# Attention, two spline MLPs and a gated convolution block on one core: output weights joined in column pairs, x normalised on ScalarE, folds between the first queries, and the MLP begun inside the drain of the attention

## The chip, the core and the metric

The kernel runs on one core of a Trainium2 chip. The metric is device time in microseconds of one execution. A core has five engines that run their own instruction streams and meet only at semaphores: TensorE (PE; its weight loads are shown as PEld), VectorE (DVE), ScalarE (ACT), GpSimd (POOL) and SyncE (SP), whose queue here issues nearly all DMAs. Each engine takes its instructions in the order in which the program lists them, so an instruction that waits holds up all that stand behind it on its engine.

## What is computed

The input is x, 8 batches of 256 tokens by 256 features, float32. Four residual blocks follow each other, each on a layer norm without weights:

```python
x = x + attention(layernorm(x))   # 16 heads, latents of 192 (queries) and 64 (keys and values), rope
x = x + ffn(layernorm(x))         # silu(x Wg) * (x Wu), then Wd; 1024 wide
x = x + conv_block(layernorm(x))  # 512 wide: ((x Wx) * D) * silu(x Wz), then Wout
x = x + ffn(layernorm(x))         # the same weights again
```

In the attention, `q_latent = LN(x wa_q)` and `kv_latent = LN(x wa_kv)` carry weights and offsets; queries, keys and values are products of them with per-head matrices; the scores are scaled by 1/sqrt(192), a softmax over 256 keys follows, and the heads' outputs go through `o_w`. The MLP weights are not given as matrices: each of the 1024 x 256 entries is a cubic spline through 2033 control points.

## The kernel before, in words

**Folds.** Per-head key matrices are multiplied into the query matrices, and per-head value matrices into the output matrices, so that keys and values stay in the 64-wide latent. `values_weights` prepares `wv_s` for that: two multiplies and a subtraction on POOL (L1169, L1172, L1175) and a sum on DVE (L862). `join_output(s)` multiplies the value and output matrices of the two heads 2s and 2s+1 on TensorE (L306) into bank O, partitions 0 to 63 only, side by side in columns. `output_weights(s)` on ACT copies them out, rounded, into the two halves of `Bo_hi`, and on DVE subtracts to `Bo_lo`.

**Precision.** Each product of two float32 matrices is done as three products of rounded (hi) and rest (lo) parts (`f32r_matmul3`, L77 to L79). So each value computed takes a copy on ACT (hi), a subtraction on DVE (lo), and only then a product: `split_x`, `split_k`, `split_q`, `us_split` / `us_rest`, `q_turned`, `unit_hi` / `unit_lo`, `split_mx`.

**Steps.** The attention is a software pipeline of 64 steps, n = 8b + s: batch b of 8, step s of 8, in each of which two heads are worked on. The order in a step is written out by hand, one `step(n)` for each engine. In step n TensorE does the row scores of step n+1 (two halves, `row_scores`, bank S1, for the row maxima on DVE, `maxima`), a query product for later (`query`, LEAD = 4 ahead, bank Q), on even n the values of two steps (`values`, bank U), the scores by key (`key_scores`), a transpose of queries (`turn_query`), and on odd n the output of a pair of steps (`output`, bank O, L77 with `Bo` and `Us`). The row maxima go by DMA into a spare row of `QT_hi`. `exps` on ACT makes E. A query needs its rope: two multiplies on DVE (`rope`, L893 and L895), one sum on POOL (`rope_sum`, L1137, through the one buffer `rtmp`).

**Softmax sums.** Values and sums of E come out of one product. `u_copy` (ACT) copies them to `usum`, a DMA spreads the sums over partitions (`sums_in`), DVE inverts them (`inverse`, L876), DMAs take them to memory and back to all partitions (`inverses_out`, `inverses_spread`, tile rB), POOL multiplies (`normalise`, L1142), ACT and DVE split (`us_split`, `us_rest`, tiles `Us_hi`, `Us_lo`), and TensorE does `output`. On DVE, `us_rest` and `inverse` stand behind both maxima and rope in an odd step. After a batch's four outputs `residual` (DVE) adds bank O to X.

**Front end.** Batches 1 and 2 are prepared in batch 0, batch b+2 within batch b: `x_stats`, `x_aggregate` (DVE), `x_rsqrt` (POOL), `x_norm` (DVE, L796, two instructions a batch, tile xn), `turn_x`, `latents` (TensorE), `z_stats`, `z_norm` (DVE), `z_affine` (POOL), `turn_k`, `turn_q` into bank F. POOL also adds up the spline weights (`tap_sum`, L1182, 5 a batch), from `tap_products` on ACT; ACT's product m waits until product m-1 has been added. `units_at(n)` puts the 12 transposes of spline weights into the last steps and the drain.

**Drain and MLP.** After step 63 the last values, sums and outputs follow (steps 64 to 68), and then `chunks`: for each of three blocks and each of four chunks of 512 tokens, columns j of 128: gate and up products (`inner`, banks mG and mUP), `down` two columns behind (bank mO, which lies on U and O). The layer norm of the next chunk runs beside them.

## Time and profile before

| | |
|---|---|
| device time, median of 3 runs | 859.97 us (858.02 to 862.34) |
| the profiled execution | 858.12 us |
| span of its instructions | 856.3 us |
| mean granted clock of TensorE in it | 0.98 of full |
| busy: PE, DVE, ACT, POOL | 90%, 54%, 42%, 29% |

The profile is of one execution on the hardware. Times are microseconds from the beginning of its span. L12 is line 12 of the kernel. A row of the timeline has the start, the time taken, the engine, the line, the operation, the tiles written and read with their shapes, how often it was repeated, and in brackets the idle time of the engine before it and what ended that. PE is TensorE's matmuls, whose ends are modelled; a gap in them is idle time. The granted clock is a share of TensorE's full clock of 2.4 GHz; its other level is 1.2 GHz.

### The profile page before, as it was taken

What the parts mean: (1) busy time and instruction counts of PE and PEld (TensorE: products, weight loads), DVE (VectorE), ACT (ScalarE), POOL (GpSimd) and SP (SyncE); (2) the same over time, 40 slices, a digit from 0 to 9 for tenths busy, and PEclk for the clock granted to TensorE, in tenths of its full rate; (3) what the DMA queues carried; (4) which work ended last, traced back from release to release, by engine and by line L of the source; (5) the groups of instructions that cost most, each with busy time, mean ns of one, the idle gap of its engine ahead of it and who ended that gap; (6) DMA issues with size and microseconds to landing.
All of it is one profiled execution on the core that took longest, in us unless ns stands there. A gap on an engine that the chain in (4) does not pass through costs nothing.

```text
span 856.3 us, 12768 instructions
## 1 busy us (share of the span) xinstructions
PE 772.2 (90%) x4320; PEld 614.4 (72%) x4320; DVE 458.3 (54%) x1020; ACT 358.8 (42%) x724; POOL 244.2 (29%) x241
## 2 busy tenths in 40 slices
PE   8657688989989898999986789999999999999997
PEld 8543466667667676666764578888878888888886
DVE  3564566666656656656565343453556565355333
ACT  2333436546554654745563432323323333232322
POOL 5444255545454554544452010000000100000000
PEclk9998899999999999999999889999999999999999
DMA  9400031131212113131221130000000000000000
GB/s 295 148 1 8 7 83 14 27 82 22 74 27 59 36 27 81 15 82 26 47 50 26 42 125 1 1 0 0 1 1 1 1 0 1 1 25 9 16 25 25
DMA packets 64536, 32.41 MB, mean 38 GB/s; under 512 B 49632, under 2 KB 57440, under 8 KB 64224
## 3 DMA queue, kind: packets, MB, share of 16 engines
q1 hardware_dynamic: 64336, 31.37, 14.0%
q8 instruction: 31, 0.51, 0.2%
q10 hardware_dynamic: 144, 0.33, 0.1%
q14 instruction: 25, 0.20, 0.1%
HBM read 26.03 MB, written 2.23 MB: 33 GB/s over the span
## 4 chain that ended last, share of the span: by engine, by line
PE 69%; DVE 14%; issue 7%; ACT 4%; DMA 3%; SPq 2%; POOL 1%; DVEq 0%; ACTq 0%; POOLq 0%
PE ps L77 19%; PE ps L78 17%; PE ps L79 17%; PE ps L399 6%; PE ps L273 3%; PE ps L376 3%; DVE Us_lo L771 3%; DVE negmax L869 2%; DVE Qt L893 1%; DVE rtmp L895 1%; DMA wqb_s<-in_wqb 1%; ACT E L636 1%; PE ps L357 1%; PE ps L356 1%; DVE QT_lo L771 1%
## 5 line engine op out<-in xcount | busy, mean ns | idle before, releaser
L869 DVE TENSOR_REDUCE negmax<-ps 128x2 fp32r<-128x512 f32 x128 | 88.2, 689 | 105.5 <-PE ps L376 102.3
L1030 DVE SCALAR_TENSOR_TENSOR htmp<-ps,silu 128x512 f32<-128x512 f32 x64 | 44.3, 692 | 141.2 <-PE ps L79 131.3
L593 ACT ACTIVATE H_hi<-htmp 128x512 fp32r<-128x512 f32 x80 | 50.6, 632 | 127.4 <-DVE htmp L1030 127.4
L1221 POOL TENSOR_TENSOR mrstd<-mvare,half 128x4 f32<-128x4 f32 x12 | 16.0, 1330 | 276.9 <-DVE mvare L1007 276.9
L736 ACT ACTIVATE silu<-ps 128x512 f32<-128x512 f32 x80 | 47.9, 598 | 109.1 <-PE ps L79 109.1
L1137 POOL TENSOR_TENSOR Qt<-Qt,rtmp 128x256 f32<-128x256 f32 x64 | 55.4, 866 | 129.7 <-DVE rtmp L895 129.7
L1182 POOL TENSOR_TENSOR rows_s<-rows_s,sprod 128x768 f32<-128x768 f32 x40 | 75.0, 1875 | 8.6 <-ACT sprod L593 8.6
L77 PE MATMUL ps<-Bo_hi,Us_hi 128*128 128x256 f32 x128 | 41.0, 320 | 35.8 <-DVE Us_lo L771 35.8
L376 PE MATMUL ps<-kT_hi,QT_hi 128*128 128x256 f32 x256 | 58.1, 309 | 16.5 <-DVE negmax L869 13.9
L636 ACT ACTIVATE E<-ps 128x512 f32<-128x512 f32 x128 | 70.6, 589 | 5.1 <-PE ps L79 3.3
L79 PE MATMUL ps<-Wd_hi,H_lo 128*128 128x256 f32 x256 | 72.4, 283 | 0.0
L78 PE MATMUL ps<-Wd_lo,H_hi 128*128 128x256 f32 x256 | 72.4, 283 | 0.0
L77 PE MATMUL ps<-Wd_hi,H_hi 128*128 128x256 f32 x256 | 72.2, 282 | 0.0
L399 PE MATMUL ps<-E,zkn 128*64 128x512 f32 x256 | 65.3, 633 | 0.0
L376 PEld LDWEIGHTS ps<-kT_hi,QT_hi 128*128 128x128 f32 x256 | 41.2, 193 | 32.8 <-issue 21.8
L593 ACT ACTIVATE Qt<-ps 128x256 f32<-128x256 f32 x64 | 24.6, 384 | 94.3 <-PE ps L357 93.5
L77 PEld LDWEIGHTS ps<-Bo_hi,Us_hi 128*128 128x128 f32 x128 | 25.6, 200 | 43.9 <-DVE Us_lo L771 43.9
L771 DVE TENSOR_TENSOR H_lo<-htmp,H_hi 128x512 fp32r<-128x512 f32 x80 | 54.7, 683 | 0.1
L77 PE MATMUL ps<-QT_hi,kT_hi 128*128 128x512 f32 x128 | 54.0, 422 | 0.7 <-DMA QT_hi<-negmax 0.7
L593 ACT ACTIVATE sprod<-basis_s,ctrl_s 128x256 f32<-128x256 f32 x120 | 51.9, 500 | 2.5 <-POOL rows_s L1182 2.4
L1142 POOL TENSOR_TENSOR usum<-usum,rB 128x512 f32<-128x512 f32 x32 | 41.1, 1286 | 38.9 <-DMA rB<-rdram 38.9
L77 PE MATMUL ps<-xT_hi,Wg_hi 128*128 128x512 f32 (+1 forms) x128 | 52.0, 406 | 0.0
(165 smaller groups left out, 2003.4 us busy)
## 6 DMA issues: line engine op xcount, KB each, us to landing
rB<-rdram SPq DMA_DIRECT2D x64, 128.0 KB, 2.9
basis_s<-in_basis SPq DMA_DIRECT2D x8, 768.0 KB, 4.9
QT_hi<-negmax SPq DMA_DIRECT2D x256, 0.5 KB, 2.0
Wn<-rows_s SPq DMA_DIRECT2D x8, 384.0 KB, 3.2
wo_s<-in_wo SPq DMA_DIRECT2D x1, 2048.0 KB, 16.1
out_x<-X SPq DMA_DIRECT2D x4, 512.0 KB, 2.9
wqb_s<-in_wqb SPq DMA_DIRECT2D x2, 768.0 KB, 9.4
X<-in_x SPq DMA_DIRECT2D x1, 1536.0 KB, 19.8
```

The costliest lines, as they stand in the source:

```text
L77: pe.matmul(out, lhsT=hi, rhs=whi, start=first, stop=False, skip_group_check=True)
L78: pe.matmul(out, lhsT=hi, rhs=wlo, start=False, stop=False, skip_group_check=True)
L79: return pe.matmul(out, lhsT=lo, rhs=whi, start=False, stop=last, skip_group_check=True)
L376: last = pe.matmul(S1[:, j * SEQ:(j + 1) * SEQ], lhsT=QT[0][:, 2 * s + j, i * P:(i + 1) * P], rhs=kT[0][:, b % 2, :], start=True, stop=True)
L399: last = pe.matmul(U[j * KVL:(j + 1) * KVL, :], lhsT=zkn[:, (m // 4) % 3, k, 0:KVL], rhs=E[:, m % 2, k, j, :, :].rearrange("p e q -> p (e ...
L593: return act.activation(dst, src, ACT.Copy, **kw)
L636: act.activation(E[:, m % 2, k, :, n % 2, :], ST[k].rearrange("p (j q) -> p j q", j=2), ACT.Exp, scale=SCALE) \
L736: act.activation(silu[:, j % 2, :], mG[:, j % 2, :], ACT.Silu).then_inc(silu_done, 1)
L771: return dve.tensor_tensor(dst, src, hi.bitcast(F32), ALU.subtract)
L869: dve.tensor_reduce(negmax[:, n % 2, i, :], S1.rearrange("p (j k) -> p j k", k=SEQ), AX.X, ALU.max, negate=True).then_inc(max_done, 1)
L1137: pool.tensor_tensor(dst, dst, rtmp[:], ALU.add).then_inc(qtok_done, 1)
L1182: pool.tensor_tensor(rows_s[:], rows_s[:], sprod[:], ALU.add).then_inc(tap_add, 1)
```

## The change

- **Joins in column pairs.** `join_output(r)` now takes four heads, in steps 0 to 3, last in the step: head 4r + 2a + j goes to partitions 64j to 64j+63 and columns 256a on. One 128x512 copy on ACT and one subtraction on DVE read the bank back, in the middle of the next step. Eight joins become four.
- **x normalised by ACT.** `x_norm` moves from DVE to ACT as an Identity activation with scale `rstd` and bias `nbias` = -mean * rstd; `negm` is made on DVE, the multiply on POOL behind the power. Adding EPS becomes a `tensor_tensor` with a constant tile.
- **Folds between the first queries.** POOL's three folds of the value weights move from step 0 to behind the first three `rope_sum`s; DVE's sum of them moves from step 1 to ahead of the first maximum. The first four queries alternate between banks Q and U (`rope_mul` of one query earlier is enough), and the first `turn_q` goes to ST0 with one wait less.
- **Sums inverted behind the maximum.** On DVE `us_rest` goes from behind rope to before the second maximum, and `inverse` to just behind it, before rope; on ACT `us_split` goes before `q_nope`.
- **MLP begun in the drain.** The loops of steps end at 64. In step 64 `turn_mx` and `split_mx` go ahead of the spline units; output 30 is last. Output 31 and its split go into the MLP's first chunk: `output(31)` after up of j = 2, and at j = 3 the two down products that j = 2 and 3 had each had one of. The gates of j = 0 and 1 wait for the units they use (2, 11), up for all 12.

```diff
@@ TensorE
-                for j in range(2):
-                    last = pe.matmul(O[0:KVL, j * HID:(j + 1) * HID], lhsT=wv_s[:, 2 * s + j, :],
-                                     rhs=wo_s[:, 2 * s + j, :], start=True, stop=True)
+                for a in range(2):
+                    for j in range(2):
+                        h = 4 * r + 2 * a + j
+                        last = pe.matmul(O[j * KVL:(j + 1) * KVL, a * HID:(a + 1) * HID], lhsT=wv_s[:, h, :],
+                                         rhs=wo_s[:, h, :], start=True, stop=True)
...
-                t.need(pe, rope_mul, 8, dq)
+                t.need(pe, rope_mul, 8, dq if dq >= LEAD or t.b > 0 else dq - 1)
...
-                if 1 <= n < 1 + PAIRS // 2:
-                    join_output(2 * (n - 1))
...
-                if 1 <= n < 1 + PAIRS // 2:
-                    join_output(2 * (n - 1) + 1)
+                if n < PAIRS // 2:
+                    join_output(n)
...
+                if n == LAST:
+                    turn_mx(Step(0, 0), 0)
                 for u in units_at(n):
                     turn_unit(u)
                 if n == LAST:
-                    pe.wait_ge(exp_done, 2 * LAST)
-                    turn_mx(Step(0, 0), 0)
+                    output(GROUPS - 2)
...
+                    if first and j == 2:
+                        output(GROUPS - 1)
+                    elif first and j == 3:
+                        pe.wait_ge(u_copied, GROUPS)
+                        pe.wait_ge(x_added, NB)
+                        for f in range(2):
+                            down(t, nf, m, 2 + f, f, Wc_, False)
...
             for q in range(LEAD):
-                query(t0, q)
+                if q == 1:
+                    pe.wait_ge(wq_lo, 4)
+                query(t0, q, (Q, U)[q % 2])
@@ ScalarE
+            def x_norm(t, dj):
+                t.need(act, xrstd_done, 1, dj + 1)
+                t.need(act, z_done, 2, 2 * dj)
+                for i in range(TT):
+                    last = act.activation(xn[:, i, :], X[:, bass.ds((t.b + dj) * TT * HID + i * HID, HID)], ACT.Identity,
+                                          bias=nbias[:, i:i + 1], scale=rstd[:, i:i + 1])
+                last.then_inc(xn_done, 1)
...
-                for j in range(2):
-                    last = copy(Bo[0][j * KVL:(j + 1) * KVL, s, :], O[0:KVL, j * HID:(j + 1) * HID])
-                last.then_inc(bo_hi, 1)
+                copy(Bo[0][:, 2 * s:2 * s + 2, :].rearrange("p a o -> p (a o)"), O).then_inc(bo_hi, 1)
...
+                if 1 <= n <= PAIRS // 2:
+                    output_weights(n - 1)
...
+                if n % 2 == 1 and 0 <= (n - 5) // 2 < GROUPS - 2:
+                    us_split((n - 5) // 2)
                 if n + LEAD < LAST:
                     q_nope(t, s + LEAD)
...
+                if s == 2 and b >= 1 and b + 2 < NB:
+                    x_norm(t, 2)
                 if s < TAPS and n < LAST:
                     tap_products(t, s)
@@ VectorE
-                dve.tensor_scalar(vare[:], mv[:, :, 1], EPS, None, ALU.add).then_inc(xvar_done, 1)
+                dve.tensor_tensor(negm[:], zero[:, 0:TT], mv[:, :, 0], ALU.subtract)
+                dve.tensor_tensor(vare[:], mv[:, :, 1], eps[:, 0:TT], ALU.add).then_inc(xvar_done, 1)
...
                     q_turned(t, s + 2)
+                if n % 2 == 1 and 0 <= (n - 5) // 2 < GROUPS - 2:
+                    us_rest((n - 5) // 2)
...
                 elif n + 1 < LAST:
                     maxima(n + 1, 1)
+                if n % 2 == 1 and 0 <= (n - 3) // 2 < GROUPS - 1:
+                    inverse((n - 3) // 2)
+                if 1 <= n <= PAIRS // 2:
+                    output_weights(n - 1)
...
                     if j > 0 or k > 0 or least > 0:
                         h_split(t, nf, m, j)
+                    if k == 0 and least == 0 and j == 1:
+                        us_rest(GROUPS - 1)
+                    if k == 0 and least == 0 and j == 2:
+                        residual(NB - 1)
...
                 if 1 <= q <= 2:
                     q_turned(t0, q - 1)
+            values_weights()
             for i in range(TT):
                 maxima(0, i)
@@ GpSimd
-                pool.tensor_tensor(rstd[:], vare[:], half[:, 0:TT], ALU.pow).then_inc(xrstd_done, 1)
+                pool.tensor_tensor(rstd[:], vare[:], half[:, 0:TT], ALU.pow).then_inc(xpow_done, 1)
+                t.need(pool, xpow_done, 1, dj + 1)
+                pool.tensor_tensor(nbias[:], negm[:], rstd[:], ALU.mult).then_inc(xrstd_done, 1)
...
             for q in range(LEAD):
                 rope_sum(t0, q)
+                if q < 3:
+                    values_weights(q)
```

## Rows read from the trace of the kernel before

**Rows 1.** The profile page: busy time and share of each engine.

```profile
PE 772.2 (90%) x4320; PEld 614.4 (72%) x4320; DVE 458.3 (54%) x1020; ACT 358.8 (42%) x724; POOL 244.2 (29%) x241
```

**Rows 2.** By stretch: busy PE, PEld, DVE, ACT, POOL; granted clock, DMA share, GB/s.

```profile
37.30:102.99 65.69, 42.52 (x171) 26.09 (x172) 35.64 (x79) 23.40 (x55) 24.89 (x24) 0.87 0.05 5
...
122.20:477.33 355.13, 316.87 (x1729) 229.40 (x1727) 215.75 (x509) 196.31 (x430) 173.67 (x165) 1.00 0.20 46
477.33:498.82 21.49, 13.99 (x72) 11.90 (x73) 6.07 (x14) 6.99 (x15) 2.53 (x2) 0.75 0.15 43
498.82:856.30 357.48, 352.88 (x2025) 308.24 (x2024) 173.17 (x344) 110.23 (x182) 14.94 (x11) 1.00 0.04 14
```

**Rows 3.** Timeline of steps 0 and 1: start, us, engine, line, tiles.

```profile
37.34 0.72 POOL L1137 TENSOR_TENSOR Qt<-Qt,rtmp 128x256 f32<-128x256 f32 x1 [1.95 <-DVE rtmp L895]
...
43.13 2.35 POOL L1169 TENSOR_TENSOR wvb<-wv_s,lnbs 128x1024 f32<-128x1024 f32 x1
43.54 4.51 DVE L796 TENSOR_SCALAR xn<-X,mv,rstd 128x256 f32<-128x256 f32 x2
...
47.98 1.87 POOL L1175 TENSOR_TENSOR wv_s<-wv_s 128x1008 f32<-128x1008 f32 x1
...
53.11 1.21 DVE L862 TENSOR_REDUCE wv_s<-wvb 128x16 f32<-128x1024 f32 x1
```

**Rows 4.** TensorE's timeline in steps 1 to 4, rows with a long wait.

```profile
48.11 1.12 PE L273 MATMUL ps<-ident,xn 128*128 128x128 f32 x4 [4.15 <-DVE xn L796]
...
63.27 0.47 PE L376 MATMUL ps<-kT_hi,QT_hi 128*128 128x256 f32 x2 [1.74 <-DVE negmax L869]
...
92.20 0.79 PE L77 MATMUL ps<-Wq_hi,ql_hi 128*128 128x512 f32 x1 [2.62 <-DVE ql L771]
```

**Rows 5.** Groups of instructions from 37.3 to 108 us, by form.

```profile
L306 PE MATMUL ps<-wo_s,wv_s 128*64 128x256 f32 x32 | 9.5, 425 | 12.1 <-DVE Bo_lo L771 10.9 <-DVE wv_s L862 1.2
...
L771 DVE TENSOR_TENSOR Bo_lo<-ps,Bo_hi 64x256 fp32r<-64x256 f32 x16 | 6.7, 416 | 19.3 <-ACT Bo_hi L593 19.2
...
L593 ACT ACTIVATE sprod<-basis_s,ctrl_s 128x256 f32<-128x256 f32 x15 | 6.5, 498 | 2.4 <-POOL rows_s L1182 2.4
```

**Rows 6.** TensorE's timeline in the first queries.

```profile
31.93 0.50 PE L77 MATMUL ps<-Wq_hi,ql_hi 128*128 128x512 f32 x1 [0.83 <-DVE rtmp L895]
```

**Rows 7.** Waits of TensorE from 108 to 470 us: sum, times, longest.

```profile
PE ps L77 <- DVE Us_lo L771: 26.1, 29, 1.4
PE ps L376 <- DVE negmax L869: 9.2, 9, 2.2
PE ps L376 <- ACT QT_hi L593: 2.1, 1, 2.1
```

**Rows 8.** Timeline of the odd steps of one batch, around output().

```profile
236.53 0.39 PE L77 MATMUL ps<-Bo_hi,Us_hi 128*128 128x256 f32 x1 [1.40 <-DVE Us_lo L771]
...
248.97 0.39 PE L77 MATMUL ps<-Bo_hi,Us_hi 128*128 128x256 f32 x1 [1.12 <-DVE Us_lo L771]
...
254.77 1.29 POOL L1142 TENSOR_TENSOR usum<-usum,rB 128x512 f32<-128x512 f32 x1
...
258.69 0.62 ACT L593 ACTIVATE Us_hi<-usum 128x512 fp32r<-128x512 f32 x1
...
261.04 0.38 PE L77 MATMUL ps<-Bo_hi,Us_hi 128*128 128x256 f32 x1 [0.62 <-DVE Us_lo L771]
...
273.57 0.39 PE L77 MATMUL ps<-Bo_hi,Us_hi 128*128 128x256 f32 x1 [0.97 <-DVE Us_lo L771]
```

**Rows 9.** Tile Us_lo: duration ns min/median/max, first and last start, form.

```profile
L771 DVE TENSOR_TENSOR Us_lo<-usum,Us_hi x32: 680/685/1949, 107.6 to 495.3; 128x512 fp32r<-128x512 f32 x32
```

**Rows 10.** Timeline of the drain.

```profile
488.39 0.58 PE L77 MATMUL ps<-Bo_hi,Us_hi 128*128 128x256 f32 x1 [2.72 <-DVE Us_lo L771]
...
496.10 0.58 PE L77 MATMUL ps<-Bo_hi,Us_hi 128*128 128x256 f32 x1 [4.78 <-DVE Us_lo L771]
...
498.82 0.63 PE L77 MATMUL ps<-xT_hi,Wg_hi 128*128 128x512 f32 x1
```

168 lines of the change are left out of this document (80 added, 88 removed).

## The prediction

> **What bounds the kernel now.** I read the page first, to see which engine sets the time, then a table of stretches cut at the stages, then the waits of TensorE, then the timeline around its longest ones. TensorE is busy for 90% of the span and no other engine for over 54% [rows 1]. So only TensorE's idle time and time at a low clock can be won; its instructions stay the same in number (16 heads are still joined, each output group is still computed). The stretches [rows 2] say where these are. From 498.82 us (the MLP) it is busy 352.88 of 357.48 us at full clock: nothing to win but an earlier start. Steps 0 to 4 (37.30 to 102.99) hold 65.69 us with 42.52 busy, at a mean clock of 0.87. The middle (122.20 to 477.33) has 316.87 busy of 355.13, at full clock. The drain, 21.49 us, has 13.99 busy at 0.75. Idle time is thus 23.2 us at the start, 38.3 in the middle, 7.5 in the drain. I cost the edits by stage.
>
> **Ahead of step 0.** Queries take two banks in turn (Q and U), so query q no longer waits for rope of query q-1; that wait is 0.83 us each time [rows 6], three times, and turn_q into ST0 skips one wait for split_k of about as much. Together some 3.3 us could be won. But POOL now does the three folds of the value weights between its four rope sums: 2.35, about 2.35 and 1.87 us, 6.6 in all [rows 3]. rope(q) still waits for the sum of q-1, since rtmp is one buffer. Counting POOL in order (sum 0.72 [rows 3], fold, sum, fold, sum, fold, sum), the third sum ends some 0.7 us earlier than before, and the last fold about 2 us after that. Then DVE reduces wvb (1.21 us [rows 3]) ahead of maxima(0, 0), which waits behind it. Row scores of step 0 sit behind that maximum. I count step 0 as beginning 1.0 us later. Bounds: 2.5 later (the whole fold in series with nothing won) to 2 earlier.
>
> **Steps 0 to 4.** What goes:
> - x_norm on DVE took 4.51 us for two instructions while POOL ran folds [rows 3]; TensorE waited 4.15 us for it [rows 4]. On ACT it should cost what ACT's 128x256 copy with a scale costs, 0.498 us [rows 5], about 0.9 for two. The added multiply of two columns on POOL costs between nothing and a whole rope sum's 0.72 us [rows 3]; I take 0.3, as it is far smaller than that. Neither reaches TensorE in step 1, whose turn_x comes behind the 2.2 us of join 0.
> - The eight joins, each through one bank with two short copies on ACT and DVE, made TensorE wait 12.1 us (10.9 on Bo_lo, 1.2 on the fold) [rows 5]. Now four joins stand last in their steps, and the bank is read back in the middle of the next step, by one 128x512 copy on each engine, so the wait should be nil. The matmuls, 9.5 us [rows 5], stay.
> - Of two further waits, 1.74 us for a maximum behind Bo_lo and 2.62 for split_q [rows 4], the first goes whole and 0.7 of the second, 2.4 us.
> - Clock: at 0.87 over 42.52 busy us some 5.5 us are lost; fewer long gaps should give back 3.
>
> What comes: exps(2) still hangs on tap_products(2), which waits for POOL's first tap sum, and that stands behind z_affine of x tile pair 1 on POOL. TensorE gets there sooner, so in step 3 it should wait about 3 us for the second row scores, whose q_turned stands behind exps(2) on ACT. In sum 4.15 + 12.1 + 2.4 + 3 - 3 - 1.0 = **17.7 us** by the beginning of step 5. Bounds: 10 (the clock gives nothing and 4 to 5 us of waits come back) to 21 (that 3 us gap is not there).
>
> **The middle.** It repeats every 50.7 us (seven batches in 355.13 us [rows 2]). In odd steps TensorE waits for Us_lo, because on DVE us_rest stands behind both maxima and rope: 1.40, 1.12, 0.62 and 0.97 us, 4.11 per batch [rows 8]; 26.1 us for 29 outputs [rows 7]. The change puts us_split before q_nope on ACT, and us_rest before the second maximum on DVE. Us_lo then ends before TensorE arrives in all four. What is queued behind us_rest (0.69 us) is the second maximum, inverse and rope. Row scores of the next step need that maximum and its query needs rope; by count of DVE's queue rope ends 0.1 to 0.5 us before TensorE needs it, so this is near.
> x_norm is the cost on ACT: 0.9 us in step 2 of a batch, ahead of tap_products and exps, and step 3 begins on ACT with q_turned, for which TensorE's second row scores wait. I count a new wait of 0.75 us there and 0.2 in step 4, where the residual on DVE is followed by the first maximum. Net 4.11 - 0.95 = 3.16 per batch for batches 1 to 5, 15.8 us. The other outputs of the 29 make 26.1 - 5 x 4.11 = 5.5 us; 4.5 of it goes (in the last batch the spline units keep DVE late). The waits of 2.0 to 2.2 us for negmax in the last steps, most of the 9.2 us, stay [rows 7]. The inverse ahead of rope frees the sync queue 0.6 to 0.9 us sooner for the load of the taps, behind which stands the one wait of 2.1 for QT_hi [rows 7]: 0.9. In sum **21.2 us**. Bounds: 9 (half the waits return elsewhere) to 28 (all 26.1 and the 2.1 go, ACT's addition hidden).
>
> A row bears on the placing of us_rest: Us_lo took 685 ns as a rule and 1949 once [rows 9], and x_norm 4.51 for two while POOL was busy [rows 3], so DVE can be held up by an operation of POOL. The Trainium skill, SBUF — State Buffer, section "SBUF: two separate sides", says that the shared pair of ports is an exclusive lock, taken also by a DVE operation with two SBUF inputs against a GpSimd operation that reads SBUF, and held for the whole instruction. By that rule us_rest, moved to where a tap sum may run, could cost more than before; that is a rival below. On the time lines of the kernel before, each tap sum on POOL begins at the end of an odd step or the start of the next, and by my count ends 0.5 us before us_rest begins in step 3 and 0.8 before it in step 5; in steps 1 and 7 none runs. I count no collision.
>
> **The drain.** Output 31 waited 4.78 us for Us_lo behind a sum that goes through memory and back, and output 30 waited 2.72 [rows 10]; the MLP began at 498.82. Now output 31 stands after the third gate and up of the MLP, down goes on from the fourth, and only output 30 is in the way. Us_lo for it still waits for the copies of units 9 to 11, so it begins at 488.5 on the old time line, takes 2.72 us at the low clock as output 31 did (498.82 - 496.10 [rows 10]), and the MLP begins at 491.2. Output 31 is then put in at full clock, half of that, 1.4 us: 498.82 - 491.2 - 1.4 = **6.2 us**. Its chain (ready at about 496.2) is covered by three gate and up pairs, which end at about 500.6; without the cover it would cost up to 4.8 again. Bounds: 2 to 9 (the clock's lost time is part of it).
>
> The added constants, negm, and tensor_tensor of 2 to 4 columns for adding EPS are counted at nothing: they lie in DVE's idle time, and one that lost its cover would cost some tenths of a us in steps 1 and 7.
>
> **Sum.** 17.7 + 21.2 + 6.2 = 45.1 us. The profiled execution took 858.12 (span 856.3 and 1.8 around it), so 813.0. The median of the runs, 859.97, is 1.85 above the profiled one: 814.9, say **815**.
>
> **Rivals.**
> - Middle waits turn into others (chance 0.22). DVE's rope or maximum, or ACT with x_norm, comes late for the shorter step; or by the locking rule us_rest meets the tap sum in steps 3 and 5. For it: margins of 0.1 to 0.8 us. Against: DVE is idle 39% of the middle [rows 2]. A collision costs 1.949 - 0.685 = 1.26 us [rows 9], twice in a batch 2.5 of the 3.2 won; over five batches some 12 us stay away: 827.
> - The start gives only 8 us (0.10): POOL's chain of z_affine, sums and taps holds steps 1 to 4, and gaps leave the clock low, 825. For it: POOL is in every long chain there.
> - Nothing in sight (0.02): TensorE was busier than the modelled ends of its matmuls say, 857.
> - Slower (0.03). us_rest stands ahead of the second maximum, so a late normalised sum (POOL after three DMAs) now stops DVE, the row maxima and all TensorE's scores, where before it stopped only the output. The sum ends at 256.06 and is used at 258.69 [rows 8], 2.6 us later; it decides once the sum comes over 2.6 + 1.6 us later, as 45 us over 29 outputs is 1.6 each. With 3 us each, 29 x 1.4 more: 900. Against: the inverse also comes earlier.
> - The forecast (0.63), own range 807 to 823.
>
> Range, 8 in 10: 806 to 831, which takes in the first two rivals; both ends of all bounds together would be 802 and 839. A measurement of this kernel tells some 0.5% (4.3 us) from no change. Faster by over that 0.95, within 0.02, slower 0.03.
>
> **What the profile after would show.** No wait of TensorE for xn or Bo_lo before step 5, and step 5 beginning near 85 us. L77's wait for Us_lo under 5 us in the middle; a batch of 47.6 us instead of 50.7; a new short wait for QT_hi in step 3. Us_lo rows of 1.2 us and over in steps 3 and 5 would be the collision. Gate matmuls of the MLP ahead of the last output, and output 31 at 0.12 us a matmul. From its beginning the MLP should last 357.5 us and 1.4. Most in danger are the 1.0 us ahead of step 0 and the 3 us gap in step 3, both counted through queues.

## The result and the profile after

The changed kernel took **813.39 us** (median of 4 runs, 808.96 to 814.77) against 859.58 for the kernel before (858.02 to 862.34) in the same comparison: a ratio of 0.9451, with a 95% interval of 0.9407 to 0.9494. The forecast was 815 with a range of 806 to 831. The profiled execution took 812.95 us, span 811.1. The same instructions of TensorE, 4320, now fill 93% of the span.

Busy time and share of each engine, kernel after (to [rows 1]):

```profile
PE 758.3 (93%) x4320; PEld 609.5 (75%) x4320; DVE 440.9 (54%) x1000; ACT 362.1 (45%) x728; POOL 236.9 (29%) x251
```

The stretches of the kernel after, cut at the same instructions as [rows 2], save that the second begins with output 1 (98.37), the one after the first. Columns as in [rows 2].

```profile
37.30:83.09 45.79, 36.57 (x171) 24.91 (x172) 24.82 (x67) 21.02 (x47) 16.44 (x22) 0.85 0.06 7
98.37:441.14 342.77, 316.25 (x1741) 232.03 (x1739) 210.13 (x508) 202.06 (x442) 167.83 (x174) 0.99 0.22 48
441.14:453.60 12.46, 9.73 (x61) 7.95 (x61) 6.61 (x17) 6.25 (x14) 1.28 (x1) 0.87 0.17 54
453.60:811.10 357.50, 352.93 (x2038) 308.63 (x2036) 172.86 (x341) 110.78 (x183) 16.26 (x12) 1.00 0.04 15
```

Read beside [rows 2], with the same marks (beginning of step 5, output 29, first gate):

| stage | before, us | after, us | won | forecast |
|---|---|---|---|---|
| up to step 5 | 102.99 | 83.09 | 19.9 | 17.7 |
| step 5 to output 29 | 374.34 | 358.05 | 16.3 | 21.2 |
| output 29 to the first gate | 21.49 | 12.46 | 9.0 | 6.2 |
| MLP | 357.48 | 357.50 | 0.0 | (1.4 lost, inside the 6.2) |

The sum, 45.2, is that of the forecast (45.1); the middle gave less and the ends more. The first of these stages is not as sharp as it looks: the third row scores, which open step 0, come at 39.35 in the profiled execution before, but at 37.16 in that of joins_only below, whose code is the same up to there. So gains of the start are better counted from these row scores: they stand at 39.61 in the changed kernel, and from there to step 5 it is 43.48 us, against 63.64 before, 20.2 won.

**The start.** Groups from 37.3 to 88 us of the kernel after (to [rows 5]): the joins' matmuls have no wait left, their differences are 4 of 670 ns, not 16 of 416, and x_norm on ScalarE takes 593 ns an instruction.

```profile
L311 PE MATMUL ps<-wo_s,wv_s 128*64 128x256 f32 x32 | 4.3, 392 | 0.0
L799 DVE TENSOR_TENSOR Bo_lo<-ps,Bo_hi 128x512 fp32r<-128x512 f32 x4 | 2.7, 670 | 0.0
...
L612 ACT ACTIVATE xn<-X,nbias,rstd 128x256 f32<-128x256 f32 x4 | 2.2, 593 | 3.9 <-POOL nbias L1138 3.9
```

The 32 matmuls of the joins are busy for 4.3 us, not 9.5. One join of the kernel after, and two of the kernel before:

```profile
45.69 1.08 PE L311 MATMUL ps<-wo_s,wv_s 128*64 128x256 f32 x8
```

```profile
54.38 1.08 PE L306 MATMUL ps<-wo_s,wv_s 128*64 128x256 f32 x4 [1.20 <-DVE wv_s L862]
...
75.00 1.97 PE L306 MATMUL ps<-wo_s,wv_s 128*64 128x256 f32 x4 [3.67 <-DVE Bo_lo L771]
```

Eight matmuls for four heads now take the 1.08 us that four took for two heads. In the trace the two matmuls of a pair, one to partitions 0 to 63 and one to 64 to 127, start 0.01 us apart and keep the 379 ns that one takes alone: they run at once. Seven of the eight joins before took 1.08 to 1.11 us, and one, behind a wait, 1.97. So of the 5.2 us between 9.5 and 4.3, 4.3 are the pairing (four times 1.08), and 0.9 the low clock of that one join.

What is left of waits there, from the kernel's timeline: VectorE's sum of the folds stands ahead of the first maximum, and TensorE waits 2.88 us behind both; then the two waits of step 3 and 4 (to [rows 4]).

```profile
36.10 1.22 DVE L880 TENSOR_REDUCE wv_s<-wvb 128x16 f32<-128x1024 f32 x1 [1.00 <-POOL wv_s L1198]
...
37.24 0.68 DVE L887 TENSOR_REDUCE negmax<-ps 128x2 fp32r<-128x512 f32 x1
...
38.06 0.67 PE L381 MATMUL ps<-kT_hi,QT_hi 128*128 128x256 f32 x2 [2.88 <-DVE negmax L887]
...
67.48 0.50 PE L381 MATMUL ps<-kT_hi,QT_hi 128*128 128x256 f32 x2 [3.42 <-ACT QT_hi L606]
...
75.96 0.80 PE L77 MATMUL ps<-Wq_hi,ql_hi 128*128 128x512 f32 x1 [2.19 <-DVE ql L799]
```

**The middle.** Waits of TensorE from 88 to 434 us in the kernel after (sum, times, longest; to [rows 7]). The 26.1 us for Us_lo are gone, and 14.2 for QT_hi stand in the place of 2.1.

```profile
PE ps L381 <- ACT QT_hi L606: 14.2, 11, 2.9
PE ps L381 <- DVE negmax L887: 8.6, 9, 2.2
```

Waits of ScalarE in the same stretch say what made QT_hi late: the taps' weights, 1.7 us a batch. In the kernel before this wait was 2.1 us, once.

```profile
ACT rows_s L606 <- DMA ctrl_s<-in_ctrl: 12.1, 7, 2.9
```

The sync queue and its neighbours at the turn of a batch, timeline of the kernel after:

```profile
195.34 0.68 DVE L887 TENSOR_REDUCE negmax<-ps 128x2 fp32r<-128x512 f32 x1
195.93 0.19 DVE L894 RECIPROCAL rinv<-rsum 128x8 f32<-128x8 f32 x1
...
197.47 0.52 SPq L1330 DMA_DIRECT2D rdram<-rinv  x1
...
199.39 0.58 SPq L1300 DMA_DIRECT2D ctrl_s<-in_ctrl  x1
...
202.51 0.60 ACT L606 ACTIVATE usum<-ps 128x512 f32<-128x512 f32 x1 [2.46 <-PE ps L404]
...
204.35 1.31 ACT L606 ACTIVATE rows_s<-basis_s,ctrl_s 128x256 f32<-128x256 f32 x3 [1.25 <-DMA ctrl_s<-in_ctrl]
...
207.17 0.50 PE L381 MATMUL ps<-kT_hi,QT_hi 128*128 128x256 f32 x2 [1.29 <-ACT QT_hi L606]
```

and the same place in the kernel before:

```profile
220.44 0.68 DVE L869 TENSOR_REDUCE negmax<-ps 128x2 fp32r<-128x512 f32 x1
...
222.72 0.37 SPq L1302 DMA_DIRECT2D rdram<-rinv  x1
...
224.50 0.58 SPq L1272 DMA_DIRECT2D ctrl_s<-in_ctrl  x1
...
229.99 1.29 ACT L593 ACTIVATE rows_s<-basis_s,ctrl_s 128x256 f32<-128x256 f32 x3
```

In the kernel after, ctrl_s landed 4.94 us after its issue and was used 4.96 after it, with a wait; in the kernel before it landed 5.44 after its issue and was used at 5.49, without one. So it had 0.05 us of cover there, and 0.02 to 0.70 in the six batches without a wait. In both kernels its issue comes 3.4 us after the end of the second maximum (196.02 and 199.39, 221.12 and 224.50). The early inverse changes little in that: it is done at 196.12, but its transfer is issued at 197.47, behind the four row transfers of the maximum. What changed is ScalarE: done with usum at 203.11, it is ready 7.1 us after the end of that maximum, where before it began the rows 8.9 after it, and it waits out the rest of the landing. Two causes fit these 1.8 us: us_rest (0.68) stands ahead of the maximum, and the output behind it no longer waits for Us_lo (1.01 in that step before). The batch is 48.8 us (row scores at 200.12 and 248.94), not 47.6.

**The drain.** Timeline of the kernel after (to [rows 10]): output 30 begins after 2.72 us of waiting again, but at full clock; the first gate follows 1.53 us later; output 31 has no wait.

```profile
452.07 0.38 PE L77 MATMUL ps<-Bo_hi,Us_hi 128*128 128x256 f32 x1 [2.72 <-DVE Us_lo L799]
...
453.60 0.39 PE L77 MATMUL ps<-xT_hi,Wg_hi 128*128 128x512 f32 x1
...
461.80 0.28 PE L77 MATMUL ps<-Bo_hi,Us_hi 128*128 128x256 f32 x1
```

### The profile page after: what moved, and what is told of

Read it like the earlier page. It is cut to its first block, busy times and chain, and to the rows that moved or that the text cites. A ratio compares the mean times of both kernels' runs of the same rounds, so it can differ in the third digit from the quotient of the medians.

```text
span 811.1 us, 12763 instructions
## 1 busy us (share of the span) xinstructions
PE 758.3 (93%) x4320; PEld 609.5 (75%) x4320; DVE 440.9 (54%) x1000; ACT 362.1 (45%) x728; POOL 236.9 (29%) x251
## 4 chain that ended last, share of the span: by engine, by line
PE 71%; ACT 6%; DVE 6%; DMA 5%; issue 5%; POOL 3%; SPq 3%; DVEq 0%; ACTq 0%; POOLq 0%
PE ps L77 19%; PE ps L78 18%; PE ps L79 18%; PE ps L404 5%; PE ps L276 4%; DMA ctrl_s<-in_ctrl 3%; PE ps L381 3%; ACT E L655 2%; ACT sprod L606 1%; DVE negmax L887 1%; DMA wqb_s<-in_wqb 1%; DMA rB<-rdram 1%; PE ps L362 1%; PE ps L361 1%; PE ps L567 1%
## 5 line engine op out<-in xcount | busy, mean ns | idle before, releaser
L1157 POOL TENSOR_TENSOR Qt<-Qt,rtmp 128x256 f32<-128x256 f32 x64 | 47.2, 738 | 89.9 <-DVE rtmp L913 89.9
L404 PE MATMUL ps<-E,zkn 128*64 128x512 f32 x256 | 63.4, 617 | 0.0
L799 DVE TENSOR_TENSOR QT_lo<-ps,QT_hi 128x512 fp32r<-128x512 f32 x64 | 43.8, 684 | 25.1 <-ACT QT_hi L606 25.1
L606 ACT ACTIVATE usum<-ps 128x512 f32<-128x512 f32 x32 | 19.2, 599 | 74.6 <-PE ps L404 74.6
```

The lines of the kernel that those rows point to most:

```text
L404: last = pe.matmul(U[j * KVL:(j + 1) * KVL, :], lhsT=zkn[:, (m // 4) % 3, k, 0:KVL], rhs=E[:, m % 2, k, j, :, :].rearrange("p e q -> p (e ...
L606: return act.activation(dst, src, ACT.Copy, **kw)
L799: return dve.tensor_tensor(dst, src, hi.bitcast(F32), ALU.subtract)
L1157: pool.tensor_tensor(dst, dst, rtmp[:], ALU.add).then_inc(qtok_done, 1)
```

## The experiments

Each is the changed kernel with one edit, unless said. Times are medians; the ratio to the kernel before has its 95% interval.

| kernel | us | ratio | step 5 begins at |
|---|---|---|---|
| changed | 813.39 | 0.9451 (0.9407 to 0.9494) | 83.1 |
| taps_early | 804.93 | 0.9371 (0.9348 to 0.9394) | 83.8 |
| order_old | 848.05 | 0.9866 (0.9841 to 0.9891) | 82.8 |
| order_xdve | 831.53 | 0.9672 (0.9637 to 0.9707) | 84.1 |
| xnorm_dve | 812.04 | 0.9444 (0.9418 to 0.9471) | 82.0 |
| inverse_late | 808.20 | 0.9431 (0.9391 to 0.9470) | 82.7 |
| rest_after_max | 811.14 | 0.9441 (0.9406 to 0.9475) | 81.8 |
| joins_old | 833.49 | 0.9697 (0.9661 to 0.9732) | 102.9 |
| joins_only (on the kernel before) | 845.71 | 0.9854 (0.9825 to 0.9882) | 86.9 |
| folds_step0 | 816.58 | 0.9507 (0.9472 to 0.9542) | 85.9 |
| drain_old | 817.28 | 0.9522 (0.9495 to 0.9549) | 81.1 |
| best | 803.59 | 0.9356 (0.9331 to 0.9381) | 79.9 |
| best_late | 803.46 | 0.9337 (0.9305 to 0.9369) | 80.8 |

**1. taps_early: the new wait of the middle.** In the loop of the sync engine:

```diff
-                if n % PAIRS == PAIRS - 1 and n < LAST:
+                if n % PAIRS == PAIRS - 2 and n < LAST:
                     rows(n // PAIRS)
-                    if n + 1 < LAST:
+                    if n + 2 < LAST:
                         taps(n // PAIRS + 1)
```

> The changed kernel with one edit: the sync engine issues the transfers of the next batch's second key-mixing rows and tap weights at the end of a batch's seventh step, not behind the returned inverses at the end of its eighth. In the changed kernel ScalarE waited 12.1 us in 7 instances for the tap weights and TensorE 14.2 us in 11 for the turned queries behind it, 1.18 to 2.90 us in step 1 of each of seven batches. Theory A (the new wait of the middle is the tap weights' transfer standing behind the inverses on the sync queue): ScalarE's wait for the tap weights falls below 2 us, the step-1 gap of TensorE from about 1.7 to under 0.5 us, the batch from 48.8 to about 47.5 us, and the time to 801 to 805 us. Theory B (ScalarE is late in step 1 by its own order of work, the transfer only happens to end last): the tap weights' wait goes, the step-1 gap stays over 1 us, the time stays within 3 us of 813. Theory C (the sync queue is full, and an earlier issue delays the row transfers of step 6): a gap appears at the row scores of step 7 or at the next normaliser, and the time is 815 or more.

Measured 804.93, 8.5 us under the changed kernel. ScalarE has no wait for ctrl_s left, and the waits of TensorE from 88 to 426 us of this kernel are:

```profile
PE ps L381 <- DVE negmax L887: 8.4, 9, 2.2
PE ps L77 <- issue: 4.0, 3, 1.7
PE ps L381 <- ACT QT_hi L606: 2.3, 5, 0.5
```

QT_hi fell from 14.2 to 2.3, and the batch is 46.8 to 46.9 us. Theory A holds. A new wait of 4.0 us, in three places of the later batches and each at the first key scores, is the part of theory C that is true. The matmuls start at 298.23, 385.89 and 391.25, each 0.1 us after the last of the four row transfers of its maximum landed (298.13, 385.80, 391.16). For the first of the three the sync queue shows why that transfer was late:

```profile
288.85 0.53 SPq L1330 DMA_DIRECT2D rdram<-rinv  x1
293.00 1.13 SPq L1338 DMA_DIRECT2D rB<-rdram  x2
294.19 2.52 SPq L1313 DMA_DIRECT2D QT_hi<-negmax  x4
```

The inverses, issued behind the loads for the taps (the last of these at 285.33), landed at 292.99, after 4.1 us, where in the changed kernel, ahead of those loads, they took 1.6 to 1.7. Their way back (rB) waits for that on the queue, and the row transfers stand behind rB.

**2. order_old, xnorm_dve, order_xdve: the order of the group work, and x_norm.** order_old on VectorE (and the like for us_split on ScalarE, back behind q_nope):

```diff
                 if n + 2 < LAST:
                     q_turned(t, s + 2)
-                if n % 2 == 1 and 0 <= (n - 5) // 2 < GROUPS - 2:
-                    us_rest((n - 5) // 2)
...
-                if n % 2 == 1 and 0 <= (n - 3) // 2 < GROUPS - 1:
-                    inverse((n - 3) // 2)
...
                 if n + LEAD < LAST:
                     rope(t, s + LEAD)
...
+                    us_rest((n - 5) // 2)
...
+                    inverse((n - 3) // 2)
```

> The changed kernel with VectorE's group work (rest of the split output, inverse) and ScalarE's split output put back behind the rotation and the copied queries; joins, x_norm on ScalarE, folds and drain as changed. Theory A (the order gave the 16.3 us of the middle but for the 4.5 of the other outputs): TensorE waits for the low half of the split output again, 25 to 29 us in the run; the tap weights' wait of ScalarE falls back to about 2 us; the batch is 50.5 to 51 us and the time 824 to 828 us. Theory B (the low half's wait came from two reads of the same memory side by VectorE and ScalarE at once, and x_norm's or the joins' new form eased it): the wait for the low half stays under 10 us, and the time is 813 to 818 us.

Measured 848.05, 34.7 us above the changed kernel and far out of both theories: Us_lo cost 39.3 us of waits in the run. The timeline of one step says why:

```profile
234.07 1.80 POOL L1206 TENSOR_TENSOR rows_s<-rows_s,sprod 128x768 f32<-128x768 f32 x1
234.10 2.32 DVE L799 TENSOR_TENSOR Us_lo<-usum,Us_hi 128x512 fp32r<-128x512 f32 x1
...
236.47 0.58 PE L77 MATMUL ps<-Bo_hi,Us_hi 128*128 128x256 f32 x1 [2.78 <-DVE Us_lo L799]
```

Five of the Us_lo took 2.31 to 2.32 us (the median is 0.68), one in each of five batches (the expectation of order_xdve below miscounts them as six). The same step of the kernel before:

```profile
248.22 0.69 DVE L771 TENSOR_TENSOR Us_lo<-usum,Us_hi 128x512 fp32r<-128x512 f32 x1
...
248.54 2.07 POOL L1182 TENSOR_TENSOR rows_s<-rows_s,sprod 128x768 f32<-128x768 f32 x1 [0.31 <-ACT sprod L593]
```

In this last pair VectorE begins 0.32 us first, keeps its 0.69, and GpSimd takes 2.07 for what takes it 1.80 to 1.85 elsewhere. In order_old GpSimd begins 0.03 us first, and VectorE ends 0.55 us after it (236.42 against 235.87), nearly a whole instruction of its own. So whoever is first goes through and the other waits for the end. This is what the Trainium skill says in SBUF — State Buffer, section "SBUF: two separate sides", of the shared pair of ports (an exclusive lock, held for the instruction); the trace agrees.

The granted clock is lost too: columns as in [rows 2], 4 us from 236 on of this kernel.

```profile
236.00:240.00 4.00, 3.53 (x16) 3.47 (x17) 1.09 (x3) 0.00 (x0) 0.00 (x0) 0.57 0.11 30
```

xnorm_dve puts only x_norm back (two tensor_scalar on VectorE, no negm and nbias):

```diff
-                    last = act.activation(xn[:, i, :], X[:, bass.ds((t.b + dj) * TT * HID + i * HID, HID)], ACT.Identity,
-                                          bias=nbias[:, i:i + 1], scale=rstd[:, i:i + 1])
+                    last = dve.tensor_scalar(xn[:, i, :], X[:, bass.ds((t.b + dj) * TT * HID + i * HID, HID)],
+                                             mv[:, i, 0:1], rstd[:, i:i + 1], ALU.subtract, ALU.mult)
```

> The changed kernel with the normalised x computed by VectorE as before (two tensor_scalar instructions a batch) and no negated mean times inverse deviation on the other engines; all else as changed. Theory A (the move to ScalarE took some 1.1 us off VectorE at the start and 1.1 in step 3 of a batch, and put the same on ScalarE ahead of the turned queries' copy there, where TensorE now waits about 0.46 us in four batches and 3.4 us in the first): 812 to 817 us, the first steps 1 to 3 us longer, the step-3 gaps of TensorE shorter by 0.3 to 0.5 us each. Theory B (x_norm on VectorE is what stalls the start, as the 4.15 us wait before): 817 to 820 us, with a wait for the normalised x of 3 to 4 us in step 0. Theory C (ScalarE is the tighter engine): 808 to 812 us.

Measured 812.04: no difference from the changed kernel that shows in the times. Theory B falls; the time stands at the edge of both others. Theory A's waits of 0.46 us in step 3 are gone, but ScalarE's wait for ctrl_s is 13.6 us, not 12.1, and TensorE still waits 13.7 us for QT_hi in all (14.2 in the changed kernel): most of what is won in step 3 is lost at the taps' weights. TensorE has no wait for xn, and the x_norm at 43.84 us took 1.15 us for both instructions, where it took 4.51 in the kernel before [rows 3] beside GpSimd's folds. So taking the folds away is enough to end that wait. Taking x_norm off VectorE is enough to end the 4.51 us too: in folds_step0 below it runs on ScalarE inside a fold of GpSimd and takes 1.09.

```profile
39.96 2.35 POOL L1191 TENSOR_TENSOR wvb<-wv_s,lnbs 128x1024 f32<-128x1024 f32 x1
40.04 1.09 ACT L612 ACTIVATE xn<-X,nbias,rstd 128x256 f32<-128x256 f32 x2 [2.13 <-POOL nbias L1139]
```

order_xdve makes both edits:

> The changed kernel with two edits undone at once: the order of the group work on both engines as before, and the normalised x on VectorE as before. With the order alone undone the time was 848.05 us, and six of the low halves of the split output took 2.32 us instead of 0.68, each while GpSimd combined the taps' products (from 234.07 and 234.10 us on), because ScalarE's x_norm put the products 1.1 us later; a wait of 2.78 us and a granted clock of 0.57 over the next 4 us followed in each batch. Theory A (it is this overlap of VectorE and GpSimd that made the old order cost 35 us and not 17): with x_norm back on VectorE no low half of the middle takes over 1 us, the batch is 50.5 to 51.5 us and the time 827 to 833 us. Theory B (the old order costs as much with any x_norm, by the queues of the engines alone): the batch stays at 54 us and over and the time at 843 to 850 us.

Measured 831.53: theory A. The largest Us_lo of the middle is back under 0.9 us, and waits for it come as before (1.40, 1.12, 0.61, 1.00 in a batch). Over the whole run these waits are 30.8 us, in 31 places.

So the order gives 19.5 us with x_norm on VectorE in both kernels (831.53 against 812.04) and 34.7 with it on ScalarE. The cause named in the expectation, products later by ScalarE's x_norm, is not what the rows show. Counted from the step's first row scores (229.27 in order_old, 244.16 before), the products end only 0.25 us later, but Us_lo begins 0.77 later and GpSimd's rope sum ends 0.75 later. Before, GpSimd then waited 0.31 us for the products (the bracket in its row above), and VectorE began first in that time; in order_old the products are there when the rope sum ends, GpSimd goes straight on, and it begins first. In that step of order_old TensorE waits 0.46 us for QT_hi, which ScalarE makes behind x_norm, and neither the kernel before nor order_xdve has that wait; that it accounts for most of the 0.77 is argued, not shown.

**3. inverse_late and rest_after_max: which part of the order pays.** The first puts only the two lines of inverse() back behind rope(), the second only us_rest() behind the second maximum, ahead of inverse().

> The changed kernel with VectorE's inverse of the sums back behind the rotation; the rest of the split output stays ahead of the second maximum. In the changed kernel the inverse was done at 196.12 us in step 7 but its transfer was issued only at 197.47, behind the rows of a maximum that had itself become later; the tap weights behind it cost 14.2 us of waits. Theory A (the early inverse gains nothing, since its transfer stands behind the maximum's rows anyway): the batch stays at 48.5 to 49 us and the time within 3 us of 813. Theory B (without it the inverse comes later still, and the tap weights with it): step-1 gaps of TensorE of 2.3 to 2.8 us, and the time is 817 to 821 us.

> The changed kernel with the rest of the split output on VectorE directly behind the second maximum, ahead of the inverse, and not ahead of the maximum. Theory A (the delayed second maximum is what made the tap weights late): in step 7 the maximum's rows are issued some 0.6 us sooner, ScalarE's wait for the tap weights falls to about 1.2 us a batch, the step-1 gap from 1.7 to 1.1 us, TensorE waits at most 0.3 us for the low half of the split output, and the time is 808 to 811 us. Theory B (the low half comes too late without its place ahead of the maximum): waits of 0.4 to 0.8 us for it in each odd step, and the time is 815 to 820 us.

inverse_late took 808.20, not slower than the changed kernel and by the medians 5 us faster (the intervals overlap). Timeline of inverse_late in its step 7, one batch:

```profile
194.04 1.31 SPq L1313 DMA_DIRECT2D QT_hi<-negmax  x2
194.59 0.20 DVE L894 RECIPROCAL rinv<-rsum 128x8 f32<-128x8 f32 x1
195.47 0.52 SPq L1330 DMA_DIRECT2D rdram<-rinv  x1
```

Done behind rope, at 194.79, the inverse still has to wait until 195.47 for the maximum's rows: the earlier place gained nothing. That is theory A's mechanism; its time, within 3 us of 813, is missed by 2. rest_after_max took 811.14: the wait for QT_hi is 7.8 us, not 14.2, and 4.7 us for Us_lo came back, in nine waits of at most 0.8. The two costs change places, each theory has half, and the intervals overlap.

**4. joins_old and joins_only.** The joins in the old form in the new kernel, and in the new form in the kernel before. The core of the second:

```diff
-                for j in range(2):
-                    last = pe.matmul(O[0:KVL, j * HID:(j + 1) * HID], lhsT=wv_s[:, 2 * s + j, :],
-                                     rhs=wo_s[:, 2 * s + j, :], start=True, stop=True)
+                for a in range(2):
+                    for j in range(2):
+                        h = 4 * r + 2 * a + j
+                        last = pe.matmul(O[j * KVL:(j + 1) * KVL, a * HID:(a + 1) * HID],
+                                         lhsT=wv_s[:, h, :], rhs=wo_s[:, h, :], start=True, stop=True)
...
-                    join_output(2 * (n - 1) + 1)
+                    join_output(n - 1)
```

> The changed kernel with the joins of the output weights as before: eight joins of two matmuls each in steps 1 to 4, each with two copies and two differences. Theory A (the joins' chain of ScalarE and VectorE gave some 10 of the 20 us of the start): waits of TensorE for the low half of the joined weights come back in steps 1 to 4, 8 to 12 us in all, and the time is 821 to 826 us. Theory B (the start is set by the folds and the queries' chain, and the joins' waits only stood where others would): under 4 us of such waits that count, and the time is 813 to 817 us.

> The kernel before with one part of the change: the output weights are joined in four steps of four matmuls over two column pairs, each with one copy and one difference, at the end of steps 1 to 4; all else as before. Undoing the joins alone in the changed kernel cost 20 us (833.49 against 813.39) and put the beginning of step 5 back to 102.9 us, where it is before. Theory A (the joins carry the whole gain of the start, in any surrounding): step 5 begins at 84 to 88 us and the time is 838 to 844 us. Theory B (they need the earlier folds and x_norm to pay: the first join cannot begin before step 1 here, and the 4.15 us wait stands): step 5 begins at 90 to 95 us and the time is 846 to 852 us.

joins_old took 833.49, 20 us more, above both theories: step 5 begins at 102.87, where it does in the kernel before, though x_norm and the folds are in their new places. The stretch up to step 5, and the joins' group from 37.3 to 106 us, of joins_old:

```profile
37.30:102.87 65.57, 45.88 (x171) 28.16 (x172) 28.55 (x77) 25.18 (x59) 18.02 (x22) 0.77 0.05 5
```

```profile
L309 PE MATMUL ps<-wo_s,wv_s 128*64 128x256 f32 x32 | 11.2, 484 | 12.6 <-DVE Bo_lo L802 12.6
```

Of the 19.8 us lost in the stretch 10.5 are idle time (the joins' waits are 12.6, and others are 2.1 less), and 9.3 are busy time: the same 171 instructions take 45.88 us, not 36.57. The joins' own 32 take 11.2 and not 4.3. Of these 6.9 us 4.3 are the pairing, which is gone, and 2.6 the low clock, at which three of the eight joins, each behind a wait, take 1.9 to 2.0 us and not 1.08. The other 2.4 are other matmuls at the low clock: it is 0.77 here against 0.85. joins_only won 12.7 us by the median, with step 5 at 86.89, the wait for xn of 4.14 us still there, and the clock at 0.90. Its four joins take 1.08 us each. In its profiled execution step 5 begins 16.1 us before that of the kernel before, but 2.2 of them lie ahead of step 0, where the code is the same, so 13.9 are the joins'. Step 5 is where theory A has it, and the time lies between the two.

**5. folds_step0.** The folds after the rope sum of step 0, VectorE's sum of them behind the rotation there:

```diff
                 if n + LEAD < LAST:
                     rope(t, s + LEAD)
+                if n == 0:
+                    values_weights()
```

> The changed kernel with GpSimd's three folds of the value weights in step 0, and VectorE's sum of them behind the rotation there. Theory A (the folds between the first queries put VectorE's sum, 1.22 us, ahead of the first maximum, and so made the 2.87 us gap ahead of the second row scores; but in step 0 they hold up GpSimd's sum for the turned queries): the gap of 2.87 us goes, the waits of TensorE for the turned queries' tile come back at 0.7 us and more in steps 0 and 1, and the first join waits; the time is 812 to 817 us. Theory B (the folds' place gave some us of the start by itself): step 5 begins 4 us or more later and the time is 817 to 822 us.

Measured 816.58. The 2.88 us gap is gone and one wait of 7.5 us for the sum of the folds stands before the first join; step 5 begins 2.8 us later. By the stages the folds' place takes 4.0 us ahead of step 0 (from the first query product to the third row scores it is 14.06 us in the changed kernel and 10.08 here) and gives back 6.5 behind it. So it is worth about 3 us, and theory A's time is met; the medians differ by 3.2 with intervals that overlap.

**6. drain_old.** Outputs 30 and 31 in steps of their own, the MLP after them (PE; ScalarE and VectorE alike):

```diff
-                if n % 2 == 1 and 0 <= (n - 5) // 2 < GROUPS - 2:
+                if n % 2 == 1 and 0 <= (n - 5) // 2 < GROUPS:
...
-            for n in range(LAST + 1):
+            for n in range(LAST + 4):
```

> The changed kernel with the drain as before: the last two outputs in steps of their own, and the MLP's first gate only behind them. Theory A (the drain gave the 9.0 us that the stage shows: two gaps and the low clock after them): the stretch from output 29 to the first gate is 20 to 22 us and the time 821 to 824 us. Theory B (most of those 9 us come from the order ahead of the drain, which is kept here): the stretch is 15 to 18 us and the time 816 to 819 us.

Measured 817.28. The stage is theory A's: 21.42 us from output 29 to the first gate, at a clock of 0.74.

```profile
435.14:456.56 21.42, 13.98 (x72) 11.90 (x73) 6.03 (x14) 6.88 (x15) 2.54 (x2) 0.74 0.13 43
```

The time is theory B's, 3.9 above the changed kernel and not 9. In the two profiled executions output 29 begins at 435.14 here and at 441.14 there, so 6 us of the difference were lost earlier, in work that both have in common: 2.0 by step 5, and 3.2 in two places where the same matmuls run at another clock:

```profile
399.08:404.24 5.16, 5.16 (x25) 4.58 (x25) 3.26 (x8) 3.61 (x8) 2.48 (x2) 0.67 0.05 3
430.69:441.14 10.45, 8.25 (x34) 4.68 (x34) 3.39 (x7) 4.87 (x10) 1.27 (x1) 0.83 0.09 17
```

in the changed kernel, and in drain_old:

```profile
395.82:399.41 3.59, 3.58 (x25) 3.28 (x26) 3.26 (x8) 3.39 (x8) 0.91 (x2) 1.00 0.03 2
426.30:435.14 8.84, 6.65 (x34) 4.19 (x34) 3.38 (x7) 4.87 (x10) 1.28 (x1) 1.00 0.11 23
```

Both places stand behind a wait of 2.0 to 3.3 us, and the clock fell in one execution and not in the other. Of the profiles of the other kernels with VectorE's new order, in whole or in part, six have 8.8 us in the second place and two 10.4. So this is a spread of executions, and the drain's worth is better read from its stage. There the changed kernel's 12.46 stands at the short end of a spread too: the ten other kernels that keep the new drain take 12.5 us in three and 13.8 in seven. Against 21.4 to 21.7 with the old drain it is worth 7.6 to 9.2 us.

**7. best and best_late.** taps_early, with values_weights() on VectorE moved as above (GpSimd's folds stay early) and, on ScalarE in step 2, exps() ahead of tap_products().

> The changed kernel with three edits: the tap weights fetched at the end of the seventh step (alone: 804.93 us), VectorE's sum of the folds behind the rotation in step 0 (the first maximum no longer waits 1.2 us), and in step 2 of the first batch ScalarE's exponentials ahead of the taps' products (the gap of 3.42 us in step 3, where ScalarE waited 4.60 us for GpSimd). Theory A (both gaps of the start are real and nothing takes their place): step 5 begins at 77 to 79.5 us instead of 83.1, and the time is 797 to 801 us. Theory B (the chain behind the gaps, queries and their turns on four engines, sets the start all the same): step 5 begins at 81 us or later and the time is 802 to 806 us.

> The fastest kernel so far (tap weights fetched early, sum of the folds in step 0, exponentials first in step 2: 803.59 us) with VectorE's inverse of the sums behind the rotation again. Theory A (the place of the inverse gives nothing, as without the early tap weights, where moving it back gave 808.20 against 813.39 us: its transfer stands behind the maximum's rows in either place): within 2 us of 803.6, no new gap of TensorE. Theory B (once the tap weights are out of the way, the early inverse lets the broadcast sums land sooner, for which GpSimd waits 40 us in 28 instances): ScalarE waits longer for GpSimd's sum (8.5 us in 8 with the early inverse), TensorE waits for the low half of the split output, and the time is 806 to 812 us.

best took 803.59. Step 5 begins at 79.9 us, 3.9 before taps_early, but output 29 only 1.4 earlier; 2.5 us are lost again in the middle, 0.7 of them in the wait at the key scores (4.7, not 4.0) and as much in one for QT_lo. By the medians 1.3 us are left, within the intervals. The 2.88 us gap ahead of step 0 is gone, but of the 3.42 us gap in step 3 2.46 are left. The time is theory B's, step 5 lies between the two. best_late took 803.46, theory A: the place of the inverse makes no difference that these runs can tell. These two are the fastest kernels measured, 0.9356 and 0.9337 of the kernel before.

## Why the prediction was right, and where it was not

- **Ahead of step 0** (1.0 later): the third row scores begin at 39.61 and not 39.35, 0.3 later, and that is luck. From the first query product it is 14.06 us, against 12.01 before, 2.05 more; only that product itself came at 25.56, where it came at 27.35 in the profiled execution before and at 25.14 in joins_only, with the same code. The chain was right, VectorE's sum ahead of the maximum as forecast, but both sizes were off: the two banks give 1.9 us (folds_step0, 10.08), not 3.3, and the folds take 4.0.
- **x_norm** (4.15 won): the term belongs to either of two edits, not to this one. Moving x_norm back costs nothing (812.04), since the folds are gone from beside it; moving the folds back leaves it at 1.09 us on ScalarE. And with the old joins both together gain 0.5 us from step 0 to step 5 (63.13, 63.64 before).
- **Joins, two further waits, clock** (12.1 + 2.4 + 3 = 17.5): 13.9 measured on the kernel before and 19.7 off the changed one, both counted from step 0. "The matmuls, 9.5 us, stay" is a step that failed: they took 4.3 us, because the two halves of a column pair run at once (4.3 of the 5.2 us won); the prediction put this at nothing. Of the two further waits that for split_q stayed, 2.19 of 2.62.
- **New gap in step 3** (3 lost): 3.42 us, a wait for QT_hi as named. Of the chain behind it only a part is shown: in best, with the taps' product out of the way of exps(2), 2.46 us of it are left.
- **Middle, Us_lo** (4.11 a batch): gone whole. New wait in step 3 (0.75): 0.46. The collision of Us_lo with the taps' sum, part of the first rival, occurs: three Us_lo of 1.05 to 1.50 us in the middle and one of 0.99, each under a tap sum. TensorE waited for one of them, 0.20 us ahead of a weight load: in its new place the tile has time to spare. In the old order, x_norm on ScalarE, which brings the collision about, costs 16.5 us (848.05 - 831.53): 8.5 in waits for Us_lo (39.3, 30.8), and the clock of 0.57 behind them.
- **The step of the middle that failed**: "The inverse ahead of rope frees the sync queue 0.6 to 0.9 us sooner for the load of the taps": 0.9 won. It came with the other sign: waits for QT_hi of 14.2 us in the place of 2.1. inverse_late shows that the early inverse gives nothing here. us_rest ahead of the second maximum delays the maximum's row transfers, these stand ahead of the inverse's and the taps' on the sync queue (rest_after_max: 7.8 us left of the 14.2), and the shorter step asks for the taps sooner, when the load before had 0.02 to 0.70 us of cover. taps_early shows that the load is what the wait is for, with 8.5 us back. The batch is 48.8 us, not 47.6, and 46.9 with the load issued earlier.
- **Drain** (6.2): 9.0 in the stage. The MLP was forecast to begin 13.9 us after output 29 (491.2 against 477.33) and began after 12.46, since output 30 ran at full clock; in seven other kernels it ran at half clock, and there the forecast is met, with 13.8. The MLP with output 31 in it took 357.50 and not 358.9. Its first gate runs at full clock here (0.39 us, 0.63 before [rows 10]). In the seven other kernels it begins at the low clock (0.47 to 0.63), and there the MLP takes 357.6 to 357.9 us, so the clock is not the whole reason, and the rest is open.

The parts undone one by one don't add up to the 46.2 us of the whole: joins 20.1, order 34.7, folds 3.2, drain 3.9, x_norm -1.4 make 60.5, since order and x_norm depend on each other, as joins and the other edits of the start do. With the order's 19.5 from the pair without x_norm on ScalarE they would make 45.3, which is a choice of pair and proves nothing. That the forecast was met within 2 us is in part luck. It rests on errors of 5 us that cancel: 2.2 and 2.8 too low at the ends, 4.9 too high in the middle.

## What to carry to other kernels

When a work item is moved ahead on one engine, follow what it pushes back through every queue that this engine feeds: here a maximum 0.7 us later moved four small transfers, and with them the taps' loads, which had at most 0.7 us of cover. A wait named for one instruction (x_norm) can belong to its neighbour on another engine (the folds); undo the suspects one at a time, and together, before either is credited, since either alone may be enough. And two edits that seem independent may not be: x_norm on ScalarE was worth nothing in one order of VectorE's queue and cost 16.5 us in the other. Last, two executions of the same instructions can differ by 2 us ahead of the first step and by 3 us of clock behind waits, so a stage is compared over several runs before its last microsecond is explained.

## What the runs showed of the hardware

- Two float32 matmuls of 64 output columns each, one written to partitions 0 to 63 and one to 64 to 127, ran at once: eight in 1.08 us, where four to partitions 0 to 63 alone took 1.08. Each kept its 379 ns.
- The Us_lo difference of VectorE and the tap sum of GpSimd, both between SBUF tiles, don't share: GpSimd's start, 0.03 us ahead or 0.32 us behind, decided whether VectorE took 2.32 us or 0.69. The held instruction ended 0.55 us after GpSimd's end each time, in order_old (236.42, 235.87) as in the changed kernel (124.16, 123.61, below). x_norm on VectorE, with one large input, is held as well: in the kernel before, its two instructions end 0.15 us after the first and the second fold. On ScalarE it is not (1.09 us inside a fold).

```profile
121.77 1.84 POOL L1206 TENSOR_TENSOR rows_s<-rows_s,sprod 128x768 f32<-128x768 f32 x1
122.72 1.44 DVE L799 TENSOR_TENSOR Us_lo<-usum,Us_hi 128x512 fp32r<-128x512 f32 x1
```

- After a wait of TensorE of 2.78 us in order_old the granted clock was 0.57 over the next 4 us. After the wait of 2.72 us ahead of output 30 its first matmul took 0.58 us, at half clock, in nine of the fourteen kernels profiled, and 0.38 or 0.39, at full, in five. In four of these five it was output 29, behind a wait of 2.2 us, that took 0.58 instead; in the fifth, joins_only, neither did. So a wait of 2 to 3 us may or may not cost the clock, with the same code.
- ScalarE's activation with a bias and a scale from tiles took 593 ns for 128x256, against 498 for the copy with a scale [rows 5]: 95 ns for the second operand. The trace agrees with the Trainium skill, ScalarE: Activation LUTs, section "What ACT_TABLE_LOAD costs", which puts each such operand at about 93 ns.
